# Window attention with group norm: centred split pixels, values in fp32r passes, reciprocals by log and exp, the sum over heads on VectorE

**Profile.** The page is one execution under the profiler, slowest core; times in us unless marked ns, Lnnn a source line. Parts: engine busy times, 40 slices in busy tenths (PEclk is TensorE's granted clock), DMA queues, the critical chain, the costliest instruction groups (busy, mean ns, idle before and its releaser), DMA issues. The chain is left out here.

```text
span 641.1 us, 42151 instructions; the slowest of 8 cores (639.0 to 641.1 us)
## 1 busy us (share of the span) xinstructions
PE 569.9 (89%) x19201; PEld 523.9 (82%) x19201; DVE 576.0 (90%) x524; ACT 459.5 (72%) x643; POOL 537.3 (84%) x277
## 2 busy tenths in 40 slices
PE   0863177899999999999999999999999999999997
PEld 0563146899999999999999999999999999999985
DVE  2877874899999999999999999999999999999986
ACT  0001005888888888888888888888888888888883
POOL 9002003899999999999999999999999999999993
PEclk9976677999999999999999999999999999999999
DMA  8999920001333333333333333311111111000013
GB/s 236 330 324 322 326 90 1 1 1 50 100 101 100 100 101 101 100 101 101 100 100 101 101 100 101 100 51 51 51 50 50 51 50 50 37 39 38 38 75 128
DMA packets 13276, 64.85 MB, mean 101 GB/s; under 512 B 1472, under 2 KB 3392, under 8 KB 13248
## 3 DMA queue, kind: packets, MB, share of 16 engines
q1 hardware_dynamic: 13248, 64.56, 31.2%
HBM read 38.86 MB, written 25.69 MB: 101 GB/s over the span
## 5 line engine op out<-in xcount | busy, mean ns | idle before, releaser
L317 POOL TENSOR_TENSOR att<-expd,rden 128x1568 f32<-128x1568 f32 x63 | 223.0, 3540 | 0.0
L735 DVE RECIPROCAL rden<-den 128x392 f32<-128x392 f32 x64 | 166.6, 2603 | 12.1 <-POOL den L310 5.5
L283 POOL TENSOR_TENSOR xn_low<-pixels,xn_high 128x784 fp32r<-128x784 f32 x64 | 119.0, 1860 | 42.5 <-ACT xn_high L343 42.5
L303 POOL TENSOR_TENSOR half<-expd 128x784 f32<-128x784 f32 x64 | 120.9, 1889 | 8.9 <-ACT expd L410 8.7
L529 PE MATMUL ps_scores<-queries,keys 32*64 32x49 f32 x8448 | 103.7, 232 | 22.7 <-issue 10.8
L720 DVE TENSOR_REDUCE smax<-ps_scores 128x392 f32<-128x1568 f32 x64 | 113.8, 1778 | 10.8 <-PE ps_scores L529 10.8
L529 PEld LDWEIGHTS ps_scores<-queries,keys 32*64 32x64 f32 x8448 | 96.9, 133 | 31.1 <-issue 31.1
L727 DVE TENSOR_TENSOR expd<-smax,ps_scores 128x1568 f32<-128x1568 f32 x64 | 114.4, 1787 | 2.2
L539 PEld LDWEIGHTS ps_out<-att,values 49*32 49x32 f32 x7936 | 78.6, 105 | 23.9 <-issue 23.9
L410 ACT ACTIVATE expd<-expd 128x1568 f32<-128x1568 f32 x64 | 96.2, 1503 | 0.8 <-DVE expd L727 0.8
L539 PE MATMUL ps_out<-att,values 49*32 49x49 f32 x7936 | 85.6, 213 | 5.8 <-issue 4.3
(11 more groups left out here) (81 smaller groups left out, 975.0 us busy)
## 6 DMA issues: line engine op xcount, KB each, us to landing
pixels<-x SPq DMA_DIRECT2D x47, 784.0 KB, 19.5
out<-pixels SPq DMA_DIRECT2D x30, 784.0 KB, 5.0
out<-pixels SPq DMA_DIRECT2D x8, 196.0 KB, 2.1
pixels<-x SPq DMA_DIRECT2D x4, 196.0 KB, 21.2
w_qkv<-w_qkv_t SPq DMA_DIRECT2D x1, 192.0 KB, 8.7
w_proj<-w_proj_t SPq DMA_DIRECT2D x1, 64.0 KB, 8.7
group<-group_mean SPq DMA_DIRECT2D x1, 64.0 KB, 8.9
```

The lines of the kernel that those rows point to most:

```text
L283: pool.tensor_tensor(xn_low[:, u % RING, :], unit_pixels(u), plain(xn_high[:, u % RING, :]), ALU.subtract).then_inc(s_low, 1)
L303: pool.tensor_tensor(half[:, :, :], a[:, 0:2, :], a[:, 2:4, :], ALU.add).then_inc(s_half, 1)
L317: pool.tensor_tensor(att[:, u % RING, :, :], expd[:, u % EXPS, :, :], rden[:, u % 2, :].unsqueeze(1).broadcast_to([P, NH, PN]), ALU.mult). ...
L735: dve.reciprocal(rden[:, u % 2, :], den[:, u % 2, :]).then_inc(s_r, 1)
```

**Old kernel.**

| what | value |
|---|---|
| time, median of 3 | 641.83 us (641.17 to 642.42) |
| profiled execution, span of the slowest core | 641.1 us |
| busy share of the span: TensorE matmul, weight load | 89%, 82% |
| busy share of the span: VectorE, ScalarE, GpSimd | 90%, 72%, 84% |
| granted TensorE clock, mean of the core | 0.965 |
| HBM traffic | 64.6 MB, 101 GB/s |

**Task.**

```python
x = x + attention(group_norm(x, G=32, eps=1e-5), w_qkv, w_proj)   # x: (8, 128, 224, 224) f32
...
# attention: windows of 7x7 pixels, N = 49 tokens each, 4 heads of 32 channels
qkv = jnp.einsum('bcxy,oc->boxy', xw, w_qkv).reshape(Bwin, 3 * C, N)
...
scores = jnp.einsum('bnhd,bmhd->bnmh', q, k) * scale
attn = jax.nn.softmax(scores, axis=-1)          # over the 4 heads, the last axis
out = jnp.einsum('bnmh,bmhd->bnhd', attn, v)
...
out = jnp.einsum('bchw,oc->bohw', out, w_proj)
```

**Patch.**

- Pixels are centred, not normalised: ScalarE writes the high part of (pixel - mean) in windows of 64 columns, VectorE the low part; the scale is folded into all three weight blocks, and the bias terms of queries and keys go. Low parts move from GpSimd to VectorE.
- Values are made from the same high and low parts in three fp32r passes for each pair of windows, 128 moving columns each, in place of fp32 matmuls; the stationary operand is the pair of windows.
- Queries and keys are written to PSUM in windows of 50 columns; scores load 49 key columns, not 64.
- The reciprocal becomes Ln and Exp on ScalarE; the sum over heads becomes one tensor_reduce on VectorE; GpSimd keeps the product.
- Values are made one unit behind (before: two), attention three behind (before: four); the order of the stages is new on every engine, and the special last units go.

```diff
-    EARLY = 26
+    EARLY = 22
...
-    TAIL = NUNIT - 4
-    LEAD_P = (LEAD + 2, LEAD + 1)
-    VALUES_FROM, ATTEND_FROM = 1, 2
+    TURNS = NUNIT // 2
+    ZERO_TURN = 2
+    VALUES_BEHIND, ATTEND_BEHIND, PROJECT_BEHIND = 1, 3, 4
...
-        w_high = sb("w_high", [P, 2, C], FP32R)
-        w_low = sb("w_low", [P, 2, C], FP32R)
-        bias = sb("bias", [P, 2])
+        w_parts = sb("w_parts", [P, 2, 3 * C], FP32R)
...
-            def low_part(u):
-                pool.wait_ge(s_xh, u + 1)
-                pool.tensor_tensor(xn_low[:, u % RING, :], unit_pixels(u), plain(xn_high[:, u % RING, :]),
-                                   ALU.subtract).then_inc(s_low, 1)
-            for u in range(RING):
-                low_part(u)
...
-            def sum_halves(u):
-                a = expd[:, u % EXPS, :, :]
-                pool.wait_ge(s_e, u + 1)
-                need(pool, s_den, u)
-                pool.tensor_tensor(half[:, :, :], a[:, 0:2, :], a[:, 2:4, :],
-                                   ALU.add).then_inc(s_half, 1)
-            def sum_heads(u):
-                pool.wait_ge(s_half, u + 1)
-                need(pool, s_r, u - 1)
-                pool.tensor_tensor(den[:, u % 2, :], half[:, 0, :], half[:, 1, :],
-                                   ALU.add).then_inc(s_den, 1)
+            pool.tensor_tensor(coef[:, :], gvar[:, :], minus_half[:, :], ALU.pow).then_inc(s_coef, 1)
             def normalise_attention(u):
                 pool.wait_ge(s_r, u + 1)
@@ -316,19 +256,9 @@
                 pool.wait_ge(s_o_ps, LEAD + u - RING + 1)
                 pool.tensor_tensor(att[:, u % RING, :, :], expd[:, u % EXPS, :, :],
                                    rden[:, u % 2, :].unsqueeze(1).broadcast_to([P, NH, PN]),
-                                   ALU.mult).then_inc(s_last if u == TAIL + 1 else s_att, 1)
-            def next_low_part(u):
-                if u >= RING:
-                    low_part(u)
-            steps([(sum_halves, -2), (sum_heads, -2), (next_low_part, 1), (normalise_attention, -3)])
-            normalise_attention(NUNIT - 3)
-            sum_halves(NUNIT - 2)
-            sum_heads(NUNIT - 2)
-            sum_halves(NUNIT - 1)
-            sum_heads(NUNIT - 1)
-            normalise_attention(NUNIT - 2)
+                                   ALU.mult).then_inc(s_att, 1)
+            steps([(normalise_attention, -1)])
...
-                act.wait_ge(s_k_ps, 2 * (LEAD + u - RING + 1))
-                act.activation(xn_high[:, u % RING, :], unit_pixels(u), ACT.Copy).then_inc(s_xh, 1)
+                act.wait_ge(s_v_ps, 2 * (LEAD + u - RING + 1))
+                act.activation(xn_high[:, u % RING, :, 0:N], by_window(unit_pixels(u)), ACT.Identity,
+                               bias=minus_mean[:, :]).then_inc(s_xh, 1)
+            act.preload_act_table_set("natural_log_exp_and_others")
             act.wait_ge(s_w, 48)
             act.activation(w_proj_high[:, :], w_proj[:, :], ACT.Copy).then_inc(s_ph, 1)
-            for u in range(RING):
-                high_part(u)
-            act.wait_ge(s_cp, 1)
-            act.activation(w_high[:, :, :].rearrange("p a c -> p (a c)"), w_qkv[:, 0:2 * C],
-                           ACT.Copy, scale=coef[:, 0:1]).then_inc(s_wh, 1)
-            act.wait_ge(s_cp, COEF_STEPS)
-            act.wait_ge(s_bias, 1)
+            act.wait_ge(s_minus, 1)
+            high_part(0)
+            act.wait_ge(s_coef, 1)
+            act.activation(w_parts[:, 0, :], w_qkv[:, :], ACT.Copy,
+                           scale=coef[:, :]).then_inc(s_wh, 1)
...
-            def normalise(u):
-                loaded(u)
-                act.wait_ge(s_v_ps, 2 * (LEAD + u - RING + 1))
-                act.activation(unit_tokens(u), by_window(unit_pixels(u)), ACT.Identity,
-                               scale=coef[:, 0:1], bias=coef[:, 1:2]).then_inc(s_xn, 1)
...
-                act.activation(queries[:, u % RING, o * TOK:(o + 1) * TOK], ps[:, 0:TOK],
-                               ACT.Identity, bias=bias[:, 0:1]).then_inc(copied, 1)
+                act.activation(by_window(queries[:, u % RING, o * TOK:(o + 1) * TOK]),
+                               windows_in(ps)[:, :, 0:N], ACT.Copy).then_inc(copied, 1)
...
+            def log_of_denominator(u):
+                act.wait_ge(s_den, u + 1)
+                act.wait_ge(s_o_ps, LEAD + u - RING + 1)
+                act.activation(rden[:, u % 2, :], den[:, u % 2, :], ACT.Ln).then_inc(s_ln, 1)
+            def reciprocal(u):
+                act.wait_ge(s_ln, u + 1)
+                act.activation(rden[:, u % 2, :], rden[:, u % 2, :], ACT.Exp,
+                               scale=-1.0).then_inc(s_r, 1)
...
-            steps([(copy_first_k, 0), (copy_first_q, 0), (copy_second_q, 0), (copy_second_k, 0),
-                   (normalise, -2), (copy_attended, -4), (next_high_part, 2), (exp, -1),
-                   (copy_first_v, -2), (copy_second_v, -2)], NUNIT - 1)
...
+            steps([(copy_second_v, -3), (exp, -3), (copy_first_k, -1), (copy_first_q, -1),
+                   (copy_second_q, -1), (copy_second_k, -1), (log_of_denominator, -3),
+                   (next_high_part, 0), (reciprocal, -3), (copy_attended, -4), (copy_first_v, -2)])
...
-                pe.matmul(ps[:, 0:TOK], w_high[:, w, :], high, start=True, stop=False)
-                pe.matmul(ps[:, 0:TOK], w_high[:, w, :], low, start=False, stop=False)
-                return pe.matmul(ps[:, 0:TOK], w_low[:, w, :], high, start=False, stop=True)
+                high = xn_high[:, u % RING, o * OCT:(o + 1) * OCT, 0:EVEN]
+                low = xn_low[:, u % RING, o * OCT:(o + 1) * OCT, 0:EVEN]
+                to = windows_in(ps)
+                w_high = w_parts[:, 0, w * C:(w + 1) * C]
+                w_low = w_parts[:, 1, w * C:(w + 1) * C]
+                pe.matmul(to, w_high, high, start=True, stop=False)
+                pe.matmul(to, w_high, low, start=False, stop=False)
+                return pe.matmul(to, w_low, high, start=False, stop=True)
+            def two_windows(part, u, w):
+                return part[:, u % RING, w:w + 2, :].rearrange("p j n -> p (j n)")
             def project_v(u, o, ps):
+                w_high = w_parts[:, 0, 2 * C:3 * C]
+                w_low = w_parts[:, 1, 2 * C:3 * C]
                 for a in range(PAIRS // 2):
                     w = o * OCT + 2 * a
-                    mm = pe.matmul(ps[:, a * C:(a + 1) * C],
-                                   xn[:, u % 2, w:w + 2, :].rearrange("p j n -> p (j n)"),
-                                   w_qkv[:, 2 * C:3 * C], start=True, stop=True)
-                return mm
+                    to = ps[:, a * C:(a + 1) * C]
+                    pe.matmul(to, two_windows(xn_low, u, w), w_high, start=True, stop=False)
+                    pe.matmul(to, two_windows(xn_high, u, w), w_high, start=False, stop=False)
+                    mm = pe.matmul(to, two_windows(xn_high, u, w), w_low, start=False, stop=True)
+                mm.then_inc(s_v_ps, 1)
...
-            def step(turn, t):
-                first_k(t)
-                first_q(t)
-                with pe.If(turn >= ATTEND_FROM):
-                    project_second(t - 5)
-                second_q(t)
-                second_k(t)
-                with pe.If(turn >= ATTEND_FROM):
-                    attend(t - 4)
-                scores(t)
-                with pe.If(turn >= VALUES_FROM):
-                    first_v(t - 2)
-                    second_v(t - 2)
-                    project_first(t - 4)
...
+            def odd_unit(turn):
+                with pe.If(turn < TURNS):
+                    first_k(1)
+                with pe.If(turn >= 2):
+                    project_first(1 - PROJECT_BEHIND)
+                with pe.If(turn < TURNS):
+                    first_q(1)
+                with pe.If(turn >= 2):
+                    project_second(1 - PROJECT_BEHIND)
+                with pe.If(turn < TURNS):
+                    second_q(1)
+                    second_k(1)
+                    banks_read(s_q_copied[1])
+                    first_v(1 - VALUES_BEHIND)
+                    banks_read(s_k_copied[1])
+                    second_v(1 - VALUES_BEHIND)
+                with pe.If(turn >= 1):
+                    attend(1 - ATTEND_BEHIND)
+                with pe.If(turn < TURNS):
+                    scores(1)
...
+            def low_part(u):
+                dve.wait_ge(s_xh, u + 1)
+                dve.scalar_tensor_tensor(xn_low[:, u % RING, :, 0:N], by_window(unit_pixels(u)),
+                                         minus_mean[:, :], plain(xn_high[:, u % RING, :, 0:N]),
+                                         ALU.add, ALU.subtract).then_inc(s_low, 1)
...
-            def reciprocal(u):
-                dve.wait_ge(s_den, u + 1)
-                dve.reciprocal(rden[:, u % 2, :], den[:, u % 2, :]).then_inc(s_r, 1)
...
+            def sum_heads(u):
                 dve.wait_ge(s_e, u + 1)
```

(115 more changed lines are left out.)

175 lines of the change are left out of this document (45 added, 130 removed).

**Estimate beforehand.** The prediction took GpSimd to bound the steady loop before and TensorE after; 0.84 us more values less 0.16 us idle, over some 62 units, gave 27 to 40 us: 641.8 + 33 = 675 us, range 635 to 705.

**Outcome.** New time over old: 1.206, so slower.

The changed kernel took 775.04 us (773.14 to 777.09) against 641.87 us for the kernel before, a ratio of 1.206 (1.200 to 1.212): 133 us slower.

A forecast was written before the change was run, and what follows sets the result against it.

The forecast's parts named there:

- The direction: Whole kernel: slower, 675 us against 641.8; chances slower 0.72, same 0.04, faster 0.24.
- its first reason: TensorE's values: 24 passes with a 128x128 load each, 0.11 us apiece, take 2.64 us a unit, 0.84 more.
- the forecast's 27 to 40 us: Steady loop: total added over some 62 units, each growing from 8.26 us to between 8.7 and 8.9 us.
- the claim that nothing else changes for TensorE: TensorE's unit: only the value passes add time, 0.84 us, less 0.16 us idle; no other cost was priced.
- TensorE's slack of 0.16 us a unit: Steady loop: TensorE's idle time per unit, subtracted from the 0.84 us that the new values add.
- 8.9 us at the worst: Steady unit: 8.26 + 0.84 - 0.16 us; 8.7 if some load hides better or issue gaps shrink.
- that is even: VectorE: losing the 2.60 us reciprocal balances gaining the 1.78 us sum and low part; about 8.0 us a unit remains.
- The forecast start and end: Outside the steady loop: bias, late centring, special last units and one stage of depth change a few us either way.

**Why the prediction was wrong.**

**The direction and its first reason held, the size of that term did not.** The forecast was that the new value passes would make TensorE the limit: 24 passes, each with its own 128x128 weight load, at 0.11 us each, 0.84 us a unit more than before. The trace has the starts of the value passes 0.11 us apart. But the piece as a whole went from 1.80 to 2.83 us, 1.03 more, with 0.17 us from its first start to its second and 0.21 from its last to the next piece. With the values in one fp32 pass of the high parts the kernel took 735.3 us, 40 us less than 775.0. That this equals the top of the forecast's 27 to 40 us is chance, because VectorE stopped the gain: with the sum over heads on GpSimd in both kernels, the same edit is worth 58 us (773.3 to 715.3).
The Trainium skill, page "TensorE: Matmul & The Clock Gate", section "LDWEIGHTS (loading the stationary operand)", gives the load as its columns divided by 1.2 in nanoseconds, whatever the number of rows. For 128 columns that is 107 ns, and the trace agrees with its 0.11 us.

**The step that failed was the claim that nothing else changes for TensorE.** The forecast added only the value passes to the old unit, took off TensorE's slack of 0.16 us a unit and said "8.9 us at the worst". What the new loop of TensorE costs besides matmuls stood at nothing. The measured unit is 10.15 us (9.63 and 10.66 in turn). The new program tests conditions of its turn 19 times in two units where the old one tests 6 times: 12 times in the even unit, 7 in the odd one. With the tests taken out of the loop, and no other work changed, the kernel took 742.9 us instead of 775.0, the unit 9.57 us instead of 10.15, and the strong alternation was gone (9.4 and 9.7 us). Some tests stand right behind a wait, where no queued work hides them. In the changed kernel 0.61 us stood before the first key pass of the even unit, 0.26 before the scores, 0.62 before the values of the even unit. The last place shows the price: the even unit has two tests between its wait for the copied queries and the first value pass, and that pass starts 0.66 us after the copy; the odd unit has none there and starts 0.05 us after it. That is 0.30 us for each of these two tests, where nothing hides them. The tests can be read in the program, and TensorE already stood idle in front of the scores in the kernel before (22.7 us in all, 10.8 of them put down to issue); the forecast did not price them.
The Trainium skill, page "Advanced Engine Details and Errata", section "Control Flow Timing", states about 108 ns for a compare-and-branch. An estimate from it is 13 more branches x 0.108 = 1.4 us for two units, or 2.1 us for all 19; the runs show 2 x (10.15 - 9.57) = 1.2 us back from taking out all 19. The size is near, but in the one place where the trace isolates two tests they cost 0.30 us each, nearly three times the page's figure, so others must have been hidden.

**The second error, on VectorE, was mis-sized and hidden.** The forecast held that VectorE loses a reciprocal of 2.60 us and gains a sum over heads and the low part of the pixels, and that this is even. The sum was priced at 1.78 us, by the maximum of the same shape, and the low part at half of that. The sum takes 2.95 us, because it reads four elements 392 apart out of SBUF, while the maximum reads PSUM; with neighbours in place of the strided elements the same instruction took 1.775 us. The low part takes 1.04 us. So "that is even" was wrong by 1.3 to 1.4 us a unit. Alone it cost nearly nothing: with the sum back on GpSimd the kernel took 773.3 us, and with the cheap read 772.8 us, since TensorE was slower still. It costs 20 us as soon as the values are short: 735.3 us with the sum on VectorE, 715.3 us with it on GpSimd.
The Trainium skill, page "SBUF — State Buffer", section "Door 1: The DMA port swizzle", says that SBUF has lines of 16 bytes and that each access which crosses to a new line pays a penalty. This sum takes every element from another line, and the trace agrees, with 2.95 against 1.775 us for neighbours.

**The sum of the terms.** Taken off one after another, the values are worth 40 us (775.0 to 735.3), the sum on VectorE 20 (to 715.3), the tests 21 (to 694.4). 52 us are left over the kernel before. By the trace about 37 of them are a unit 0.58 us longer, in small gaps and slightly wider passes on TensorE, and most of the others lie in the first units and the end. That part was read from the trace and not shown by a run. The order of taking off matters, as each limit hides the next: the tests alone are worth 32 us, the values alone 40, the sum alone 2.

**The main cause of the measured outcome** is TensorE's sequence for one unit, which grew from 8.27 to 10.15 us. Of these 1.88 us, 1.02 are the values in 24 passes, whose starts are as far apart as weight loads of this size, and 0.58 are the conditional tests, by the kernel without them. The remaining 0.27 are read from that kernel's trace: 0.14 between the first key pass and the values, which now wait for the copy of the queries, 0.11 mostly at the turn of the loop, 0.02 before the scores. That TensorE and not VectorE sets the unit is shown by the kernel with 50 of 180 us of VectorE's work taken away: the time stayed at 773 us.

**The forecast start and end** ("a few us either way") was near for the end, 6 us longer. It left out the granted clock. The first four steps of the unit loop took 41.5 us against 28.3, some 6 us more than four longer units explain, with a clock of 0.76 between 110 and 130 us, where it was 1.00 before. Three later falls to 0.50, of about 7 us each on the slowest core, cost 2 us each. How much of the loss in the first units is the clock's was not taken apart.

**What to carry to other kernels.**

When TensorE is full to 98%, price its program like its matmuls. In this kernel conditional tests behind waits and between short pieces were idle time, 0.58 us a unit, and writing the first and last turns out gave back 32 us of 133. Look at where the price of a short pass comes from: here passes of 128 moving columns started 0.11 us apart, like the halves of an fp32 matmul, so three of them cost half as much again as the two halves. Price an instruction by a row with the same memory and the same stride, not the same shape alone. And before moving work between engines, look at which engine's sequence closes the unit: 50 us less on another one bought nothing here, and the same edit was worth 2 or 20 us, or 40 or 58, depending on what stood behind it.

**What the runs showed of the hardware.**

- A tensor_reduce of 1,568 elements to 392 took 1,781 ns from PSUM across banks, 1,775 ns from SBUF with neighbours, and 2,952 ns from SBUF with elements 392 apart.
- GpSimd's product of 1,568 elements took 3,540 ns before and 4,074 ns after, and 4,353 ns between 220 and 400 us with the values in one fp32 pass, though GpSimd had less to do. What slows it was not tested.
- Ln and Exp of 392 elements took 532 and about 509 ns on ScalarE, against 2,603 ns for VectorE's reciprocal of the same elements.
- Two conditional tests between a wait and the next matmul of TensorE delayed that matmul by 0.61 us (0.66 us after the awaited copy, against 0.05 without them).
- TensorE's granted clock fell from 1.00 to 0.50 for about 7 us at three places of the loop whose unit takes 10.15 us (near 200, 425 and 650 us on the slowest core), and not once after 104 us in the kernel before, whose unit takes 8.27 us. Why was not tested.
